# A selective scan on one Trainium2 chip: even steps scanned in place in PSUM, odd steps' product with C moved to GpSimd

## The diff under test

In even steps the scan writes over its decays in PSUM, and VectorE multiplies by C from there into `h`. In odd steps the scan is in place in `h` as before, and GpSimd multiplies by C in `h`, three steps behind its product with B. The pair additions are gone, so PE adds four states in every step. As a scan in place in PSUM overwrites the first token's zero decays, ScalarE writes them itself in every even step; the memsets of VectorE for them are gone. The decays of an even step now wait for the product with C two steps back.

```diff
-PAIRED = ((13,), (), (1, 5, 9), (1, 3, 5, 7, 9, 11, 12, 13, 14, 15))
-PAIRS_LAG = 4
+POOL_LAG = 3
 SUM_LAG = 4
+def by_pool(s):
+    return s % 2 == 1
+def products_by(pool, s):
+    return sum(by_pool(i) == pool for i in range(s))
...
+        zeros = sb("zeros", [P, SQ])
...
-                    at_least(sp, p_done, JB * (g - 1))
+                    at_least(sp, dve_p_done, products_by(False, JB * (g - 1)))
+                    at_least(sp, pool_p_done, products_by(True, JB * (g - 1)))
...
-            def add_pairs(s):
+            def times_c(s):
                 un, k = s // STEPS, s % STEPS
-                if s >= 0 and k in PAIRED[un]:
-                    pool.wait_ge(p_done, s + 1)
-                    pool.tensor_tensor(states(s)[:, 0:2], states(s)[:, 0:2],
-                                       states(s)[:, 2:4], ALU.add).then_inc(pairs_done, 1)
+                if s >= 0 and by_pool(s):
+                    q = k // JB
+                    if products_by(True, s) == products_by(True, s - k % JB):
+                        pool.wait_ge(c_loaded[q % 2], 16 * ((NQ * un + q) // 2 + 1))
+                    pool.wait_ge(scan_done, s + 1)
+                    pool.tensor_tensor(states(s), states(s), c_all[:, q % 2], ALU.mult).then_inc(pool_p_done, 1)
...
                 times_b(s // STEPS, s % STEPS)
-                add_pairs(s - PAIRS_LAG)
+                times_c(s - POOL_LAG)
...
-                at_least(act, scan_done, s - 1)
-                if k < 2:
-                    act.wait_ge(decay_reset, 2 * un + k + 1)
+                if by_pool(s - 2):
+                    at_least(act, scan_done, s - 1)
+                else:
+                    at_least(act, dve_p_done, products_by(False, s - 1))
+                if s == 0:
+                    act.wait_ge(consts_ready, 2)
                 lo, hi = (1, T) if d == FWD else (0, T - 1)
+                if k < 2 or not by_pool(s):
+                    first = 0 if d == FWD else T - 1
+                    act.activation(decay_ps[:, k % 2, :, first:first + 1], zeros[:, :, None], ACT.Copy)
...
-                parts = SQ // 2 if k in PAIRED[un] else SQ
-                for i in range(parts):
+                for i in range(SQ):
                     last = pe.matmul(y_ps[:, j, :], ident[:], states(s)[:, i, :], start=False,
...
-                row = scan_order(states(s), d)
-                dve.tensor_tensor_scan(row, scan_order(decay_ps[:, k % 2], d), row, 0.0, ALU.mult, ALU.add)\
+                decay, row = scan_order(decay_ps[:, k % 2], d), scan_order(states(s), d)
+                dve.tensor_tensor_scan(row if by_pool(s) else decay, decay, row, 0.0, ALU.mult, ALU.add)\
                     .then_inc(scan_done, 1)
...
-                dve.tensor_tensor(states(s), states(s), c_all[:, q % 2], ALU.mult)\
-                    .then_inc(p_done, 1)
+                dve.tensor_tensor(states(s), decay_ps[:, k % 2], c_all[:, q % 2], ALU.mult).then_inc(dve_p_done, 1)
...
                 scan(un, k)
                 if s in (0, 1):
                     first_softplus(s + 2)
-                if s:
-                    times_c(s - 1)
+                times_c(s)
```

More of the change, by code:

```diff
@@ L345, in build @@
         exp_done = sem("exp_done")
-        decay_reset = sem("decay_reset")
         w_done = sem("w_done")
         scan_done = sem("scan_done")
-        p_done = sem("p_done")
-        pairs_done = sem("pairs_done")
+        dve_p_done = sem("dve_p_done")
+        pool_p_done = sem("pool_p_done")
         sum_done = sem("sum_done")
@@ L585, in _ @@
             pool.memset(ones[:], 1.0)
+            pool.memset(zeros[:], 0.0)
             pool.wait_ge(pool_init, 1)
@@ L612, in _ @@
                 back(s)
-            for s in range(STEPS * UNITS, STEPS * UNITS + PAIRS_LAG):
-                add_pairs(s - PAIRS_LAG)
+            for s in range(STEPS * UNITS, STEPS * UNITS + POOL_LAG):
+                times_c(s - POOL_LAG)
                 back(s)
@@ L1025, in sum_states @@
                 d, q, j = un % 2, k // JB, k % JB
[L1026 to L1029, removed]
+                pe.wait_ge(pool_p_done if by_pool(s) else dve_p_done, products_by(by_pool(s), s + 1))
                 if k == 0 and un < 2:
@@ L1040, in sum_states @@
                               skip_group_check=True)
-                parts = SQ // 2 if k in PAIRED[un] else SQ
-                for i in range(parts):
+                for i in range(SQ):
                     last = pe.matmul(y_ps[:, j, :], ident[:], states(s)[:, i, :], start=False,
-                                     stop=(q == NQ - 1 and i == parts - 1), skip_group_check=True)
+                                     stop=(q == NQ - 1 and i == SQ - 1), skip_group_check=True)
                 last.then_inc(sum_done, 1)
@@ L1340, in conv @@
                 last.then_inc(second_x_read if un == 1 else bank_read_dve, 1)
-            def reset_decay(d, buf):
-                first_token = 0 if d == FWD else T - 1
-                dve.memset(decay_ps[:, buf, :, first_token:first_token + 1], 0.0).then_inc(decay_reset, 1)
             def scan(un, k):
@@ L1356, in times_c @@
                 un, k = s // STEPS, s % STEPS
-                q, j = k // JB, k % JB
-                if j == 0:
+                q = k // JB
+                if by_pool(s):
+                    return
+                if products_by(False, s) == products_by(False, s - k % JB):
                     dve.wait_ge(c_loaded[q % 2], 16 * ((NQ * un + q) // 2 + 1))
                 dve.wait_ge(scan_done, s + 1)
-                dve.tensor_tensor(states(s), states(s), c_all[:, q % 2], ALU.mult)\
-                    .then_inc(p_done, 1)
+                dve.tensor_tensor(states(s), decay_ps[:, k % 2], c_all[:, q % 2], ALU.mult).then_inc(dve_p_done, 1)
             def rounded(un):
@@ L1599, in _ @@
                 conv(un, 1)
-            for buf in range(2):
-                reset_decay(FWD, buf)
             dve.wait_ge(neg_a_made, 1)
@@ L1624, in _ @@
                     first_softplus(s + 2)
-                if s:
-                    times_c(s - 1)
+                times_c(s)
                 if s == 2:
                     second_modulation()
-                if k >= STEPS - 2 and un + 1 < UNITS:
-                    dve.wait_ge(scan_done, s + 1)
-                    reset_decay(1 - un % 2, k % 2)
                 if un and k in GATE_AT:
@@ L1653, in _ @@
                 back(s)
-            times_c(STEPS * UNITS - 1)
             for s in range(STEPS * UNITS, BACK_END):
```

## What the kernel has to compute

```python
def _selective_scan(xi, dt, Bm, Cm, A, D):
    def step(h, inp):
        dt_t, B_t, C_t, x_t = inp
        dA = jnp.exp(dt_t[..., None] * A)
        h = dA * h + (dt_t * x_t)[..., None] * B_t[:, None, :]
        y = jnp.einsum('bds,bs->bd', h, C_t)
        return (h, y)
    h0 = jnp.zeros((xi.shape[0], DI, DS), xi.dtype)
    ...
    _, ys = jax.lax.scan(step, h0, inps)
    return jnp.swapaxes(ys, 0, 1) + xi * D
...
r = fwd + jnp.flip(bwd, 1) + h
```

## Baseline

| what | before |
|---|---|
| median of 3 runs | 449.05 us (448.25 to 449.96) |
| span of the profiled execution, slowest core | 446.4 us (cores: 431.6 to 446.4) |
| VectorE (DVE) busy | 394.6 us, 88% |
| PE busy | 304.7 us, 68% |
| GpSimd (POOL) busy | 263.0 us, 59% |
| of it for the step sizes of later units (9 operations) | 25.3 us |
| ScalarE (ACT) busy | 217.9 us, 49% |
| VectorE's share of the chain that ended last | 58% |
| VectorE busy from 100 to 320 us, in four windows of 55 us | 54.75, 54.76, 54.86, 54.52 us |

### Its profile

The page is one execution under the profiler, slowest core; times in us unless marked ns, Lnnn a source line. Parts: engine busy times, 40 slices in busy tenths (PEclk is TensorE's granted clock), DMA queues, the critical chain, the costliest instruction groups (busy, mean ns, idle before and its releaser), DMA issues.

```text
span 446.4 us, 4264 instructions; the slowest of 8 cores (431.6 to 446.4 us)
## 1 busy us (share of the span) xinstructions
PE 304.7 (68%) x1399; PEld 238.2 (53%) x1399; DVE 394.6 (88%) x443; ACT 217.9 (49%) x458; POOL 263.0 (59%) x145
## 2 busy tenths in 40 slices
PE   3759516995475677945385859395719384989896
PEld 3456315884243566834263748264518263867775
DVE  1847899999999999999999999999999999853564
ACT  3438747942573835203657471575315152462372
POOL 5000595698997383792237878949927474381054
PEclk9989655998958697785698969858858889989999
DMA  7923306520211202002022040211201000000010
GB/s 209 317 84 75 118 0 184 153 93 5 94 40 55 95 0 98 0 0 94 0 94 80 15 145 1 93 48 47 93 3 66 17 1 0 1 1 0 1 36 25
DMA packets 9439, 27.72 MB, mean 62 GB/s; under 512 B 1157, under 2 KB 3592, under 8 KB 8842
## 3 DMA queue, kind: packets, MB, share of 16 engines
q1 hardware_dynamic: 9414, 27.45, 19.1%
q10 hardware_dynamic: 4, 0.00, 0.0%
HBM read 26.79 MB, written 0.66 MB: 61 GB/s over the span
## 4 chain that ended last, share of the span: by engine, by line
DVE 58%; issue 20%; PE 10%; DMA 6%; ACT 2%; POOL 2%; SPq 2%; DVEq 0%; POOLq 0%
DVE h L1352 29%; DVE h L1362 7%; DMA in_w_sb<-in_w_dram 4%; PE decay_ps L1141 3%; DVE xi L1335 2%; PE work_ps L1057 2%; DVE entry_part L1467 1%; DVE sp_e L1378 1%; DVE u L1376 1%; PE decay_ps L996 1%; DMA bc_all<-bc_scratch 1%; DVE weighted L1554 1%; DVE entry L1469 1%; POOL h L560 1%; DVE in_w_sb L1515 1%
## 5 line engine op out<-in xcount | busy, mean ns | idle before, releaser
L560 POOL TENSOR_TENSOR h<-u,bc_all 128x1024 f32<-128x1024 f32 x64 | 180.7, 2843 | 101.1 <-PE y_ps L1043 54.0
L778 ACT ACTIVATE decay_ps<-dt,neg_a 128x255 f32<-128x255 f32 x256 | 106.5, 462 | 133.3 <-DVE h L1352 117.9
L1352 DVE TENSOR_TENSOR_SCAN h<-decay_ps,h 128x1024 f32<-128x1024 f32 x64 | 145.8, 2278 | 2.4 <-POOL h L560 2.4
L1043 PE MATMUL y_ps<-h,ident 128*128 128x256 f32 x456 | 127.1, 432 | 16.9 <-DVE h L1362 16.9
L1043 PEld LDWEIGHTS y_ps<-h,ident 128*128 128x128 f32 x456 | 99.0, 222 | 36.6 <-DVE h L1362 18.6
L1362 DVE TENSOR_TENSOR h<-h,bc_all 128x1024 f32<-128x1024 f32 x64 | 90.6, 1417 | 0.0
L1103 PE MATMUL work_ps<-h_part,in_w_sb 128*128 128x256 bf16 x192 | 25.8, 292 | 20.9 <-DVE h_part L1492 12.2
L567 POOL TENSOR_TENSOR h<-h 128x512 f32<-128x512 f32 x14 | 21.4, 1531 | 31.2 <-DVE h L1362 31.2
L1008 PE MATMUL work_ps<-xi,xproj_sb 128*128 128x256 f32 (+1 forms) x64 | 22.2, 503 | 20.8 <-ACT xi L696 20.8
L1103 PEld LDWEIGHTS work_ps<-h_part,in_w_sb 128*128 128x128 bf16 x192 | 19.4, 104 | 27.2 <-issue 12.8
L996 PE MATMUL work_ps<-h_t,in_w_sb 128*128 128x256 f32 x112 | 27.5, 397 | 6.7 <-ACT z L704 5.6
(11 more groups left out here) (195 smaller groups left out, 449.1 us busy)
## 6 DMA issues: line engine op xcount, KB each, us to landing
bc_all<-bc_scratch SPq DMA_DIRECT2D x32, 512.0 KB, 4.1
in_w_sb<-in_w_dram SPq DMA_DIRECT2D x2, 1024.0 KB, 14.5
h<-idx_row_dram SPq DMA_DIRECT2D x1, 1024.0 KB, 12.7
h<-wmod_dram SPq DMA_DIRECT2D x1, 1024.0 KB, 16.7
out_w_sb<-out_w_dram SPq DMA_DIRECT2D x1, 1024.0 KB
xproj_sb<-xproj_dram SPq DMA_DIRECT2D x1, 640.0 KB, 13.2
x_buf<-x_dram SPq DMA_DIRECT2D x2, 256.0 KB, 6.9
h<-wmod_dram SPq DMA_DIRECT2D x1, 512.0 KB, 5.8
```

The lines of the kernel that those rows point to most:

```text
L560: pool.tensor_tensor(states(s), u[d][:, j:j + 1, :].broadcast_to([P, SQ, T]), b_all[:, q % 2], ALU.mult).then_inc(w_done, 1)
L778: last = act.activation(decay_ps[:, k % 2, i, lo:hi], dt[d][:, j, lo:hi], ACT.Exp, scale=neg_a[:, d, j, SQ * q + i:SQ * q + i + 1])
L1043: last = pe.matmul(y_ps[:, j, :], ident[:], states(s)[:, i, :], start=False, stop=(q == NQ - 1 and i == parts - 1), skip_group_check=True)
L1352: dve.tensor_tensor_scan(row, scan_order(decay_ps[:, k % 2], d), row, 0.0, ALU.mult, ALU.add)\
```

## Timing with the edit

Run time went down by 5.9%.

The changed kernel takes 416.64 us (median of 4 runs, 414.95 to 419.19) against 448.65 us before (4 runs, 448.25 to 449.96): ratio 0.9405, 95% interval 0.9323 to 0.9486. The profiled execution took 416.66 us, its slowest core spans 414.9 us (cores 402.6 to 414.9), and 420 us had been forecast.

What follows compares the result with a forecast made beforehand. The prediction took VectorE to bound the 329 us of steps. From 449 us it took off 52 us of products with C and added 23 us of waits and blocked work: 420 us, range 403 to 438.

Steps and rivals of the forecast that it cites:

- The bound: Between first and last scan, 329 us for 64 steps: VectorE busy in nearly all of it, ScalarE and GpSimd waiting for it.
- One reading: GpSimd's idle time in the steps before the change: the prediction read it as waiting for VectorE.
- the forecast 265 and 277 us: Time needed in the steps after the change: GpSimd about 265 us, VectorE about 277, almost level.
- 52 us fall off: VectorE's products with C: 32 of 64 stay, read from PSUM at about 1.2 us, 38 us instead of 90.6.
- 2.45 us an operation: GpSimd's products with B and C after the change: 96 operations, 235 us instead of 202.
- The way to a slower kernel: GpSimd becomes the bound, its operations at 3.5 us: 495 us in all, at 3.1 us 457; slower given 0.08.
- The blocked other work: VectorE's other small operations in the steps, blocked more often: some 7 us of the gain return.
- 23 us back: Part of the gain returning as waits in the steps: some 12, 7 and 4 us.
- VectorE and GpSimd being late in turn: In the steps, the two almost level and GpSimd only three steps ahead: some 12 us of waits.
- late exponentials: Even steps' exponentials, begun only after the product two steps back, come late behind ScalarE's other work: some 4 us.
- 12 had been forecast: PE's sum: 28 more matmuls of 0.43 us, 12 us on an engine that isn't the bound.

## Review

### Why the prediction came out right, and which of its steps missed

**The main cause.** The change scans the even steps in place in PSUM and multiplies by C from there, and gives the odd steps' products with C to GpSimd. The changed kernel took 416.64 us against 448.65 (ratio 0.9405), because VectorE's products with C, which lay on the engine that sets the pace, fell from 92.0 to 39.2 us (mean of the cores): half of them left for GpSimd, and those that stayed read PSUM and are never held up by GpSimd. For 32 products each the two parts are worth about the same: 26.3 us of steps for the move and 26.7 for PSUM, counted from a kernel without pair additions whose product stands where the change puts it, right behind its own scan instead of behind the next step's (473.02 us). That new order costs about as much as one part gains, so with the move alone the kernel took 448.27 us and with PSUM in the even steps alone 448.85, no better than before. A move isn't needed for a gain: with every step in PSUM and no product with C on GpSimd it took 427.4 us (0.956).

**The bound.** The prediction had VectorE as the bound of the steps, busy in nearly all of them. It held before (3.9 us idle of 324.3), and VectorE is the busiest engine after too (15.6 idle of 294.8). But part of that busy time is GpSimd's doing: with half of GpSimd's products with C left out and none of VectorE's work changed, the kernel took 397.02 us. One reading was off: of GpSimd's 101.1 us of idle time ahead of its products with B before the change, the trace puts 54.0 to PE's sum, not to VectorE. The two engines were also further apart after the change than the forecast 265 and 277 us: on the slowest core GpSimd was busy 252.4 us of the steps and VectorE 287.5.

**"52 us fall off".** Forecast from 90.6 to 38 us, measured from 92.0 to 39.2. The reason given for the size, that work with one operand in PSUM escapes the hold-up, held in each kernel: all 32 products from PSUM, and all 64 where every step used it, took 1217 to 1226 ns on the slowest cores, and products in SBUF up to 3.4 us. The Trainium skill, SBUF — State Buffer, "Who interferes with whom", states that a VectorE instruction with at most one SBUF input, outside the two-port modes, does not contend with GpSimd, and one with two SBUF inputs does; the traces agree, with these numbers beside it.

**GpSimd.** Forecast 2.45 us an operation and 235 us in all, measured 2444 and 2452 ns and 233.9 us on the slowest core. The way to a slower kernel, 3.1 us or more each, did not come. Nor did it with the odd products moved and every scan in SBUF, where the product with B took 2684 ns; that kernel was no faster than before mainly for another reason, its products on VectorE, which took 2160 ns each.

**The step that was missing: the order.** The change also puts VectorE's product behind its own scan instead of behind the next one. The prediction said nothing of it and so priced it at zero. Alone it costs 27 us (475.6 us, 1.062): each product starts 0.11 us later behind the scan ahead of it, 7 us in 64 steps, and, which is more, 27.6 of 64 products per core are held up by GpSimd instead of 12.4, so that the products take 118.5 us instead of 92.0. The changed kernel doesn't pay the larger part, as it has no product left on VectorE with both operands in SBUF. This step hid behind a sum that came out, and it is why the move taken alone is worth nothing: with it and the old order the kernel took 433.56 us (0.968), with it and the new order 448.27. For PSUM alone this wasn't tried in the old order.

**The blocked other work.** The prediction gave 7 us for VectorE's other operations, blocked more often. Their own durations rose by 5.6 us (98.6 to 104.2): the large step-size operations took 11.0 us more, others less. The whole price of GpSimd here is larger than that: with half of GpSimd's product with C left out, VectorE's other operations fell by 21.7 us and the kernel by 19.6, to 397.02 us. In this stretch of the changed kernel two step-size operations, which at one place of the kernel with every step in PSUM took 1.22 and 1.23 us undisturbed, take 3.37 and 3.26:

```profile
246.02 3.37 DVE L1393 SCALAR_TENSOR_TENSOR sp_e<-sp_e 128x1024 f32<-128x1024 f32 x1
...
248.27 3.33 POOL L582 TENSOR_TENSOR h<-h,bc_all 128x1024 f32<-128x1024 f32 x1
...
249.42 3.26 DVE L1396 SCALAR_TENSOR_TENSOR u<-sp_e,u 128x1024 f32<-128x1024 f32 x1
...
251.56 3.33 POOL L570 TENSOR_TENSOR h<-u,bc_all 128x1024 f32<-128x1024 f32 x1
```

The Trainium skill, Perfetto Trace Analysis, "Optimizing Scalar/DVE Operations", warns that moving work between VectorE and GpSimd might not help, as they share an SBUF read port; with VectorE's product behind its own scan the move alone indeed didn't (448.27 us), behind the next one it did (433.56 us, 0.968).

**The waits, and why 23 us back came out.** The prediction put 12 us on VectorE and GpSimd being late in turn and 4 on late exponentials, 16 in all; VectorE's idle time rose by 11.7 (mean of the cores). Its waits for GpSimd rose from 1.4 to 8.0 us, those for ScalarE from 0.1 to 3.0, of them 1.9 for the exponentials, and gaps under 0.15 us from 2.4 to 4.5. The sum of 23 us is partly luck: 5.6 us of longer instructions and 11.7 of idle time are 17.3, and the other 5.8 are overlap between the records of neighbouring instructions, which the prediction had no term for. In the old order a product's record began 0.08 us before the end of the scan ahead of it. The 0.11 us by which a product now starts later are 32 x 0.11 = 3.5 us, an estimate, spread over the small gaps and the lost overlap.

**The pair additions and PE.** Taking the additions away alone gave 0.995, with an interval that reaches 1.001. PE's 28 more matmuls, 56 records in the trace, raised its busy time in the sum by 11.5 us, where 12 had been forecast, and VectorE never waited for PE in the steps of the changed kernel. This is PE's sum before:

```profile
L1043 PE MATMUL y_ps<-h,ident 128*128 128x256 f32 x456 | 127.1, 432 | 16.9 <-DVE h L1362 16.9
```

The traces show who loses a meeting: the engine that starts second. All 221 products held up in the kernel with the new order alone began while an operation of GpSimd was running, and so did all 99 before (eight cores together). Of the 248 GpSimd products that began during a product of VectorE before, 247 took over 2.7 us. Where the two started within 0.3 us of each other, VectorE was first in 155 of 169 cases before and GpSimd in 95 of 127 with the new order. Open is whether the 0.11 us alone decides who is first; that wasn't tried by itself. Nor was it tried to keep the old order with the scan in PSUM.

### What to carry to other kernels

Where VectorE sets the pace and GpSimd streams SBUF beside it, count VectorE's instructions with both operands in SBUF first, and look at their shortest and longest duration: the difference is what a placement in PSUM can give back, and it can decide whether moving work to GpSimd pays at all. Price an instruction's new place in its engine's queue like a new instruction, even where the instruction stays the same; here that alone cost 6%. Where a sum comes out, take its parts alone all the same: 23 us back came out because the waits had been put 4 us too high and a term of about 6 us was missing, and the larger cost of the new order was cancelled by another part of the change.

### What was not expected of the hardware

The order of two instructions of VectorE, with the same work and the same operands, changed the kernel by 27 us. Scans never lengthened (2251 to 2299 ns in every kernel, in SBUF or PSUM), while a small cast of 128x128 values took 2.3 us beside GpSimd, against 0.23 us where GpSimd stood idle, in the trace with half of GpSimd's products with C:

```profile
186.95 2.26 DVE L1482 CAST entry_part<-entry 128x128 bf16<-128x128 f32 x1
```

```profile
170.15 0.23 DVE L1483 CAST entry_part<-entry 128x128 bf16<-128x128 f32 x1
```

One operation, which adds one to 128x128 values, took 6.5 us on four of the eight cores of the changed kernel and 1.9 on the others. On the slowest core its record runs through three operations of GpSimd that follow each other without a gap and ends with the last of them, at 141.5 us. By this record an instruction can be held up by several operations in a row.

```profile
134.48 2.35 POOL L582 TENSOR_TENSOR h<-h,bc_all 128x1024 f32<-128x1024 f32 x1
134.98 6.55 DVE L1553 TENSOR_SCALAR imp_sb<-imp_sb 128x128 f32<-128x128 f32 x1
136.80 4.64 POOL L570 TENSOR_TENSOR h<-u,bc_all 128x1024 f32<-128x1024 f32 x2
```
